# Second attention stage: row maxima spread over the array in two rounded passes, products one unit ahead, values in halves, tail in halves

## The edit

- Maxima: the float32 operands on 16 rows are replaced by a fp32r identity and the negated maxima split into a rounded part and a rounded remainder. Both are multiplied over all 128 rows and accumulated, so each head takes two fp32r matmuls.
- The products of a unit's first two parts are issued one unit ahead; those of unit 0 before the gate rows are transposed. The values of a unit are issued in two halves with other work between them.
- The key tiles with zeroed parity (the masks) are made by GpSimd after the layer norm, not beside it. The gates use banks 4 and 5 instead of 2 and 3.
- A one-column exponential is issued on ScalarE ahead of the units.
- Tail: tiles are normalized one unit earlier, the last two together; growing and adding to x are done in halves of four tiles, the adding by VectorE alone. Before, GpSimd added the first six tiles.

```diff
-    ig, fg, nab, F, a, negM, em, ones = (area(k.SC, 8192 + S * i, S) for i in range(8))
+    ig, fg, nab, F, a, em, ones = (area(k.SC, 8192 + S * i, S) for i in range(7))
...
-    nrm = k.sb("l4_nrm", [P, 4, A_NH])
+    nrm = k.sb("l4_nrm", [P, 4, 2 * A_NH])
+    picks = k.sb("l4_picks", [P, P], F32R)
+    negM = [k.sb(f"l4_negM_{n}", [P, S], F32R) for n in ("hi", "lo")]
+    dummy = k.sb("l4_dummy", [P, 1])
...
+            pool.wait_ge(s["xn_ready"], NT)
             for par in range(2):
                 nc.gpsimd.tensor_scalar(kpar[par], k.ctxT[:], k.parity[:, par:par + 1], float(A_HD) ** -0.5, ALU.mult, ALU.mult
...
-                if i in (5, 7):
-                    squared((i - 5) // 2)
-                    scaled((i - 5) // 2)
+                if i in (4, 6):
+                    squared((i - 4) // 2)
+                    scaled((i - 4) // 2)
             squared(2)
             scaled(2)
             scaled(3)
-            pool.wait_ge(grown, 1)
-            nc.gpsimd.tensor_tensor(k.x[:, 0:6, :], k.x[:, 0:6, :], heads[:, 0:6, :], ALU.add).then_inc(added, 1)
...
-                        last = nc.tensor.matmul(bank[2 + i][32 * b:32 * (b + 1), 0:S], wt[:, c, 16 - 16 * i:48 - 16 * i],
+                        last = nc.tensor.matmul(bank[4 + i][32 * b:32 * (b + 1), 0:S], wt[:, c, 16 - 16 * i:48 - 16 * i],
...
-            for i, r in enumerate((a, em)):
-                pe.wait_ge(rows_ready, i + 1)
-                for c in range(2):
-                    last = nc.tensor.transpose(bank[6 + i][:, c * P:(c + 1) * P], r[:, c * P:(c + 1) * P], k.ident[:])
-                last.then_inc(gT_full, 1)
-                if i == 0:
-                    pe.wait_ge(negm_ready, 1)
-
-            def maxima(n):
-
-                u, j = divmod(n, 4)
-                b, c = divmod(u, 2)
-                wait_slot(pe, exp_done, n, 2)
-                for e in range(2):
-                    row = 32 * b
-                    h = 8 * c + 2 * j + e
-                    last = nc.tensor.matmul(bank[4 + n % 2][:, e * S:(e + 1) * S],
-                                            k.ident[row:row + A_NH, row + h:row + h + 1].to_broadcast([A_NH, P]),
-                                            negM[row:row + A_NH, :], start=True, stop=True)
-                last.then_inc(mb_full, 1)
 
             def products(u, i):
 
@@ -1753,20 +1734,43 @@
                         if par == 1:
                             last.then_inc(qk_full, 1)
 
-            def values(u):
+            pe.wait_ge(keys_ready, 2)
+            products(0, 0)
+            products(0, 1)
+            for i, r in enumerate((a, em)):
+                pe.wait_ge(rows_ready, i + 1)
+                for c in range(2):
+                    last = nc.tensor.transpose(bank[6 + i][:, c * P:(c + 1) * P], r[:, c * P:(c + 1) * P], k.ident[:])
+                last.then_inc(gT_full, 1)
+                if i == 0:
+                    pe.wait_ge(negm_ready, 1)
+
+            def maxima(n):
+
+                u, j = divmod(n, 4)
                 b, c = divmod(u, 2)
-                pe.wait_ge(prod_done, 3 * (u + 1))
-                if u:
-                    pe.wait_ge(sums_ready, u)
-                for half in range(2):
-                    for tc in range(2):
-                        for w in range(4):
-                            h = 4 * half + w
-                            rhs = piece(u, 2)[:, h * P:(h + 1) * P] if tc else piece(u, half)[:, w * S:(w + 1) * S]
-                            last = nc.tensor.matmul(bank[6][32 * w:32 * (w + 1), half * S + tc * P:(half + 1) * S],
-                                                    v1[:, 2 * b + tc, 8 * c + h, :], rhs, start=(tc == 0), stop=(tc == 1))
-                            if half == 1 and tc == 1:
-                                last.then_inc(pv_done, 1)
+                wait_slot(pe, exp_done, n, 2)
+                for e in range(2):
+                    row = 32 * b + 8 * c + 2 * j + e
+                    for part in range(2):
+                        last = nc.tensor.matmul(bank[4 + n % 2][:, e * S:(e + 1) * S], picks[:, row:row + 1].to_broadcast([P, P]),
+                                                negM[part][:], start=(part == 0), stop=(part == 1))
+                last.then_inc(mb_full, 1)
+
+            def values(u, half):
+                b, c = divmod(u, 2)
+                if half == 0:
+                    pe.wait_ge(prod_done, 3 * (u + 1))
+                    if u:
+                        pe.wait_ge(sums_ready, u)
+                for tc in range(2):
+                    for w in range(4):
+                        h = 4 * half + w
+                        rhs = piece(u, 2)[:, h * P:(h + 1) * P] if tc else piece(u, half)[:, w * S:(w + 1) * S]
+                        last = nc.tensor.matmul(bank[6][32 * w:32 * (w + 1), half * S + tc * P:(half + 1) * S],
+                                                v1[:, 2 * b + tc, 8 * c + h, :], rhs, start=(tc == 0), stop=(tc == 1))
+                        if half == 1 and tc == 1:
+                            last.then_inc(pv_done, 1)
 
...
-            pe.wait_ge(keys_ready, 2)
             pe.wait_ge(v1_ready, 1)
             pe.wait_ge(emT_ready, 1)
             for i in range(UN):
-                for j in range(3):
-                    if i + 1 < UN:
-                        maxima(4 * (i + 1) + j)
-                    products(i, j)
+                if i + 1 < UN:
+                    maxima(4 * (i + 1))
+                    maxima(4 * (i + 1) + 1)
+                else:
+                    pe.wait_ge(exp_done, 4 * UN)
+                    pe.wait_ge(heads_ready, 4)
+                products(i, 2)
+                if i:
+                    values(i - 1, 0)
+                if i + 1 < UN:
+                    maxima(4 * (i + 1) + 2)
+                    products(i + 1, 0)
+                    products(i + 1, 1)
+                if i:
+                    values(i - 1, 1)
                 if i + 1 < UN:
                     maxima(4 * (i + 1) + 3)
-                if i:
-                    values(i - 1)
                 if i >= 3:
                     if i > 3:
                         pe.wait_ge(heads_ready, i - 3)
                     turn_sums(i - 3, 7)
-            values(UN - 1)
-            turn_sums(5, 0)
-            turn_sums(6, 1)
-            turn_sums(7, 2)
+            turn_sums(5, 4)
+            values(UN - 1, 0)
+            values(UN - 1, 1)
+            turn_sums(6, 0)
+            turn_sums(7, 1)
...
+            nc.vector.tensor_copy(picks[:], k.ident[:])
...
-            nc.vector.tensor_scalar(negM, nab, -1.0, None, ALU.mult).then_inc(negm_ready, 1)
+            chain.done(nc.vector.tensor_scalar(negM[0][:], nab, -1.0, None, ALU.mult))
+            nc.vector.scalar_tensor_tensor(negM[1][:], nab, -1.0, negM[0][:].bitcast(F32), ALU.mult, ALU.subtract).then_inc(negm_ready, 1)
...
+            def normalize(t, at, tiles=1):
...
+                src = k.psum[:, 512 * at:512 * (at + tiles)].rearrange("p (t h d) -> p t h d", h=A_NH, d=32)
...
-            def grow(n, t0, t1):
-                h = by_head(heads[:, t0:t1, :])
-                g = slice(A_NH * t0, A_NH * t1)
+            def grow(n):
+                h = by_head(heads[:, 4 * n:4 * (n + 1), :])
+                g = slice(4 * A_NH * n, 4 * A_NH * (n + 1))
                 dve.wait_ge(std_ready, n + 1)
-                dve.wait_ge(scaled_ready, 3 + n)
+                dve.wait_ge(scaled_ready, 2 * (n + 1))
                 chain.done(nc.vector.reciprocal(hvar[:, g], hstd[:, g]))
-                nc.vector.tensor_tensor(h, h, hvar[:, g].unsqueeze(2).to_broadcast([P, A_NH * (t1 - t0), A_HD]), ALU.mult
+                nc.vector.tensor_tensor(h, h, hvar[:, g].unsqueeze(2).to_broadcast([P, 4 * A_NH, A_HD]), ALU.mult
                                         ).then_inc(grown, 1)
 
+            def add(n):
+                ts = slice(4 * n, 4 * (n + 1))
+                dve.wait_ge(grown, n + 1)
+                nc.vector.tensor_tensor(k.x[:, ts, :], k.x[:, ts, :], heads[:, ts, :], ALU.add)
+
             for i in range(UN):
-                weigh(i)
-                if i >= 4:
-                    normalize(i - 4, 7)
+                weigh(i, 0)
+                weigh(i, 1)
                 if i in (5, 7):
-                    means((i - 5) // 2)
-                if i == 7:
-                    variances(0)
-            variances(1)
-            normalize(4, 7)
-            normalize(5, 0)
+                    variances((i - 5) // 2)
+                weigh(i, 2)
+                if i >= 3:
+                    normalize(i - 3, 7)
+                if i in (4, 6):
+                    means((i - 4) // 2)
+            normalize(5, 4)
             means(2)
-            normalize(6, 1)
-            normalize(7, 2)
+            grow(0)
+            normalize(6, 0, 2)
             means(3)
             variances(2)
             centered(3)
             variances(3)
-            grow(0, 0, 6)
```

(72 more changed lines are left out.)

## The program it belongs to

```python
x = x + _L2_xattn_ref(_layernorm(x), ctx, ctx, Wi, bi, Wf, bf, ln_scale)     # q = layernorm(x), k = v = ctx

x_ = jnp.concatenate([q, k, v], axis=-1)
ig, fg = x_ @ Wi + bi, x_ @ Wf + bf                     # (b, nh, s, 1) each
log_f = jax.nn.log_sigmoid(fg)
log_f_cum = concatenate([0, cumsum(log_f)])
log_D = where(lower triangle, differences of log_f_cum, -inf) + ig transposed
max_log_D = jnp.max(log_D, axis=-1, keepdims=True)
D = jnp.exp(log_D - max_log_D)                          # s x s, for each of 4 batches and 16 heads
C = (qh @ kh.T) / sqrt(16) * D
Cn = C / (jnp.maximum(jnp.abs(C.sum(-1)), jnp.exp(-max_log_D)) + 1e-6)
h = Cn @ vh
hn = (h - mean(h)) * rsqrt(var(h) + 1e-6) * ln_scale    # over the 16 values of a head
```

## Where the time went without the edit

| | us |
|---|---|
| time, median of 3 runs | 1794.99 (1792.39 to 1797.42) |
| the profiled execution, own time | 1794.66 |
| its span, first to last instruction | 1792.8 |
| TensorE busy in the span | 1587.4 (89%) |
| VectorE busy | 1165.9 (65%) |
| ScalarE busy | 937.1 (52%) |
| GpSimd busy | 595.0 (33%) |
| granted TensorE clock, mean of the span | 0.911 of full speed |

### One profiled run, no edit

How to read it: one execution, slowest core, us unless ns; L and a number is a source line. 1 busy time by engine, 2 the same in 40 slices (tenths; PEclk the granted TensorE clock), 3 DMA queues, 4 the chain that set the end, 5 groups by cost and what they waited for, 6 DMA issues and landing times. The chain is left out here.

```text
span 1792.8 us, 23948 instructions
## 1 busy us (share of the span) xinstructions
PE 1587.4 (89%) x8671; PEld 1212.9 (68%) x8671; DVE 1165.9 (65%) x2387; ACT 937.1 (52%) x1626; POOL 595.0 (33%) x401
## 2 busy tenths in 40 slices
PE   6869989999888898998997894899992999999998
PEld 3546456666654477777775563688881899999997
DVE  5854577767642489899897347555547766666665
ACT  4631345555543588888886552322211566666664
POOL 1000000000001244444444124354530666666664
PEclk9979989999988999899899566799995899999999
DMA  3040100000001000000000400000003111111000
GB/s 136 2 159 0 56 0 1 0 1 1 1 1 71 1 1 1 1 1 1 1 1 29 195 1 1 1 1 1 1 1 120 48 48 48 48 48 48 1 1 24
DMA packets 16548, 49.24 MB, mean 27 GB/s; under 512 B 3880, under 2 KB 4784, under 8 KB 14512
## 3 DMA queue, kind: packets, MB, share of 16 engines
q1 hardware_dynamic: 15280, 47.20, 7.5%
q10 hardware_dynamic: 1152, 0.53, 0.1%
HBM read 46.67 MB, written 1.05 MB: 27 GB/s over the span
## 5 line engine op out<-in xcount | busy, mean ns | idle before, releaser
L2420 DVE SCALAR_TENSOR_TENSOR x_sb<-bank,SC_late_sb,x_sb 128x256 f32<-128x256 f32 x512 | 206.3, 476 | 128.8 <-PE bank L2351 128.8
L2456 POOL TENSOR_TENSOR l_a_lo_sb<-SC_late_sb,l_a_hi_sb 128x512 fp32r<-128x512 f32 x136 | 177.7, 1308 | 63.9 <-ACT SC_late_sb L2441 63.9
L1496 POOL MEMSET ctx_sb<- 90x2048 f32 x1 | 1.8, 1801 | 516.7 <-POOLq L901 516.7
L2436 ACT ACTIVATE SC_late_sb<-bank 128x512 f32<-128x512 f32 x136 | 80.2, 590 | 143.2 <-PE bank L2337 143.2
L2351 PE MATMUL bank<-l_w_hi_sb,l_a_hi_sb 128*128 128x256 f32 x544 | 153.7, 282 | 1.3 <-DVE x_sb L2415 1.3
L2351 PE MATMUL bank<-l_w_hi_sb,l_a_lo_sb 128*128 128x256 f32 x544 | 153.9, 283 | 0.0
L2351 PE MATMUL bank<-l_w_lo_sb,l_a_hi_sb 128*128 128x256 f32 x544 | 153.9, 283 | 0.0
L1510 POOL TENSOR_TENSOR WB_sb<-l_keyexp_sb 128x1035 f32<-128x1035 f32 x32 | 61.5, 1942 | 243.0 <-DVE WB_sb L1451 94.9
L2447 POOL TENSOR_TENSOR l_w_lo_sb<-WA_late_sb,l_w_hi_sb 128x512 fp32r<-128x512 f32 x68 | 88.4, 1302 | 116.7 <-DVE l_w_hi_sb L2373 116.7
L1562 ACT ACTIVATE WA_sb<-bank,l_negm_sb 128x1024 f32<-128x1024 f32 (+1 forms) x96 | 102.5, 1103 | 22.1 <-PE bank L1332 22.1
L2337 PE MATMUL bank<-l_xT_hi_sb,l_w_hi_sb 128*128 128x512 f32 x272 | 107.4, 395 | 0.0
(11 more groups left out here) (396 smaller groups left out, 4252.1 us busy)
## 6 DMA issues: line engine op xcount, KB each, us to landing
WA_late_sb<-experts SPq DMA_DIRECT2D x68, 256.0 KB, 2.6
WB_sb<-l_gu SPq DMA_DIRECT2D x1, 5632.0 KB, 19.5
WB_sb<-l_dn SPq DMA_DIRECT2D x1, 3072.0 KB, 26.3
ctx_sb<-ctx SPq DMA_DIRECT2D x2, 1024.0 KB, 6.7
WB_sb<-l_w SPq DMA_DIRECT2D x2, 1024.0 KB
WA_sb<-l_wq SPq DMA_DIRECT2D x1, 2048.0 KB, 11.7
WA_sb<-l_wo SPq DMA_DIRECT2D x1, 2048.0 KB, 18.1
WB_sb<-l_up_e SPq DMA_DIRECT2D x1, 2048.0 KB, 9.3
```

What stands on the lines that cost most here:

```text
L2420: last = nc.vector.scalar_tensor_tensor(k.x[:, t, :], src[:, m * D:(m + 1) * D], route[:, t, i - R_SHC:i - R_SHC + 1], k.x[:, t, :], ALU.m ...
L2436: nc.scalar.activation(r[:, g % 4, :], bank[g % 4][:], ACT.Relu).then_inc(relu_used, 1)
L2456: nc.gpsimd.tensor_tensor(aT[1][:, i % R_AHEAD, ts], sq[:, g % 4, :], aT[0][:, i % R_AHEAD, ts].bitcast(F32), ALU.subtract).then_inc(a_lo_ ...
```

## Measured

Faster: a run takes 0.94% less time than it did.

| | before | after |
|---|---|---|
| time, median of 3 runs, us | 1794.99 (1792.39 to 1797.42) | 1778.26 (1776.51 to 1778.70) |
| ratio | | 0.9906, 95% interval 0.9888 to 0.9924 |
| span of the profiled execution, us | 1792.8 | 1776.7 |

The kernel became 16.7 us faster; 20 had been forecast, in a range of 1764 to 1787. The stage itself, from its first instruction (GpSimd's sum of gate weights) to the first matmul of the next stage, went from 137.5 to 120.6 us. I cut it at four events that both timelines show. "Exponentials" is from the start of the first to the end of the last, "drain" from there to the end of the last transposes of sums, "tail" from there to the next stage.

What follows compares the result with a forecast made beforehand. TensorE, held by the maxima at clock 0.50, was taken to bound the stage's unit loop, then ScalarE; loop minus 16, start, drain and tail minus 2 each sum to minus 22, taken as 20: 1775 us, range 1764 to 1787.

Steps and rivals of the forecast that it cites:

- The maxima were the load that held TensorE, and on 128 rows the clock would rise: Unit loop: maxima, 51.0 us busy, TensorE's longest demand; two fp32r passes halve each matmul's cost, clock granted mostly afterwards.
- the lost overlap with the products: Unit loop, counted against the gain: maxima on 128 rows can no longer run beside products in other rows; no separate size.
- Then ScalarE is the limit, 65 us: Unit loop: exponentials 55 us, about 60 with copies of sums; span falls from 81 to 65 with waits, minus 16.
- Products ahead help: Behind the last exponential: products issued ahead shorten the drain, minus 2 us.
- The start, 2 us forecast: Before first exponential: 1.28 us table load leaves path, layer norm without GpSimd beside it, one extra VectorE operation: minus 2.
- The tail, 2 us forecast: Tail: GpSimd's 3.42 us addition, which slowed VectorE, goes; half the growing moves forward, VectorE does the adding: minus 2.
- The other side named: Unit loop: clock stays 0.50, 128-row maxima queue without overlap, unit 1 us longer; 1801 us with tail's gain; slower 0.03.
- The doubt that took 2 us off the sum: TensorE's granted clock may flap, so 20 us is taken instead of the sum of 22.

## Looking back

### Why the prediction landed in its range, and which of its steps missed

The forecast was 1775 us (minus 20), the result 1778.26 (minus 16.7, ratio 0.9906 with an interval of 0.9888 to 0.9924). The main cause of the gain is the new maxima (rounded passes on all 128 rows in place of float32 passes on 16) with the higher clock that came with them: put alone into the old kernel they gave 15.3 us (1780.68 against 1795.95), and with the float32 maxima put back alone the changed kernel took 1803.71 us, 25.5 more. In the stage's own timeline this gain does not show where it was forecast, because the new order of TensorE's work took 10 us of it back in the unit loop. The forecast put 16 of its 22 us on that loop; there the exponentials went from 81.1 to 78.5 us only. The difference between the two kernels lies in the start (up to the first exponential, 6.7 us), the tail (from the last transposes of sums to the next stage, 5.2), the loop (all exponentials, 2.6) and the drain between loop and tail (2.4), together 16.9 us of the stage. That the sum still came out near the forecast is luck: the loop fell short by 13.4 us, and the other three parts gave 8.3 us more than was put on them.

- **The maxima were the load that held TensorE, and on 128 rows the clock would rise: held.** With the new maxima alone in the old kernel the exponentials took 68.6 us instead of 81.1 and the kernel 1780.68 us against 1795.95 beside it. Over the exponentials the granted clock is 0.58 of full speed before, 0.79 with the new maxima alone and 0.76 in the changed kernel. A pass did cost half: eight took 2.05 us instead of 3.78, both at 0.50. With the new maxima alone ScalarE worked 4.1 to 5.3 of 10 us while the clock was at 0.50 (1.2 GHz) and over 7 once it was at 0.96 to 1.00 (2.4 GHz, or nearly all of it). The first three units, at the lower clock, took 28.9 us where they had taken 29.1; the last five, at the higher one, 39.6 where they had taken 52.0. So the cheaper passes alone gave next to nothing and the clock gave the gain. That they gave nothing by themselves fits the lost overlap with the products, which the forecast named; no run parts it.
- **"Then ScalarE is the limit, 65 us": failed, and this is the step that missed.** The forecast took the loop as a competition of loads (ScalarE's 60 us against TensorE's) and priced the waits behind products and values at 5 us. The 60 was itself misread: it counted 64 exponentials of 128 columns, where the trace has 48, which makes the exponentials 31.1 + 18.2 = 49.3 us and not 55; and ScalarE is busy for 45.0 us of the old loop, copies included. So an expected loop of 65 us left some 20 us for waits and not 5. In the changed kernel no engine is the limit: over its exponentials TensorE is busy 59.3 us of 78.5 and ScalarE 44.5.

  A unit is one round trip: fourth group of maxima, exponentials, zeroing by GpSimd, weighing by VectorE, last products, half of the values, third group of maxima, products ahead, the other half, fourth group again, 10.1 us long in the middle of the loop. ScalarE waits 37.6 us over all units, where it had waited 36.0. The new order makes it: the third group of maxima now stands behind the last products, and these wait for the weighing of a unit whose exponentials have just ended. Moving that group ahead of them, with nothing else changed, took the last five units from 53.3 to 48.3 us (at a clock of 0.86 against 0.81) and the exponentials from 78.5 to 73.5 (1774.40 us in all); keeping the whole old order with everything else of the change took them to 68.5 us.

  Part of the cost is the clock: with the old order and the new maxima it was 1.00 over the last five units, in the changed kernel 0.81. The fifth unit took 9.50 us at 0.82 in the changed kernel, 7.96 us at 1.00 in the changed kernel with the masks put back beside the norm, and 7.07 us at 1.00 in the old order with the new maxima: by these single profiles 1.5 us go with the clock and 0.9 with the round trip itself.
- **Products ahead help: held only in part.** The drain behind the last exponential got 2.4 us shorter, 2 had been forecast. But with the new maxima and the old order it was also 12.4 us, so the shorter drain is as likely the clock's as the order's. What the new order does give is the earlier normalizing: with all of the change but the order, the tail was 17.3 us instead of 13.0.
- **The start, 2 us forecast, 6.7 measured: right mechanism, too small.** The forecast had the load of the exponential's table (1.28 us) off the path and the layer norm free of GpSimd. The eight normalizations beside GpSimd's masks take 5.65 us, alone 2.67; the addition of the epsilon just before them took 1.46 us beside the masks and 0.17 after; and the transposes follow the normalizations. With the masks put back beside the norm the first exponential came 4.7 us later, at 21.7 us of the stage, and the kernel took 1785.72 us.
- **The tail, 2 us forecast, 5.2 measured: the reason given was the smaller part.** GpSimd's addition of 3.42 us slows VectorE, as forecast: the multiplication beside it took 3.75 us for 512 columns, where 1536 took 1.76. But with growing and adding put back as before, the tail was 14.4 us and not 18.2. Most of the 5.2 us is work moved ahead into the loop by normalizing a unit earlier (4.3 us, 17.3 against 13.0), which the forecast did not count.
- **The other side named (clock stays at 0.50, a unit 1 us longer) did not come.** The unit hardly got shorter either, 9.8 us on average after 10.1. The doubt that took 2 us off the sum, that the clock may flap, was right in kind: between 1015 and 1050 us the clock of the changed kernel, in slices of 5 us, alternates between 0.66 and 1.00. TensorE is busy 2.8 us of 5 in the slices at 1.00 and 4.6 to 5.0 in those at 0.66. With the old order and the new maxima no such alternation follows the rise, so beside the new maxima it comes with the new order; what in it makes the clock fall, no run shows.

The Trainium skill, SBUF — State Buffer, section "SBUF: two separate sides", says that VectorE and GpSimd share a pair of ports, which the instruction that comes first holds until it is done; of VectorE's instructions it names those in a mode that uses both ports, and those with two inputs in SBUF while GpSimd reads SBUF. The multiplication here is of the second kind. The normalizations (407 ns alone, 774 ns beside GpSimd) and the 3.75 us multiplication beside a 3.42 us addition agree with it.

In the kernel before, TensorE has work in all of 1010 to 1050 us and is granted 0.50; the second half of it:

```profile
1030.00:1050.00 20.00, 20.00 (x116) 14.63 (x116) 6.12 (x5) 8.98 (x26) 3.57 (x5) 0.50 0.00 1
```

The Trainium skill, TensorE: Matmul & The Clock Gate, section "Part 1: The HAM clock gate", says that the gate follows how busy TensorE has been and that activity releases it. By busy time alone this stretch would run at 1.00; the trace differs, and the measurement decides: with the same number of maxima on 128 rows instead of 16 the clock rose at about 1030 us, though only after three units at 0.50. The 128-row transposes of sums were not what raised it there, as the first of them came at 1045.4 us; in the kernel before, the rise (0.50 from 1050 to 1055 us, 0.92 from 1055 to 1060) does come with its first transposes at 1055.3 us.

Still open: why the clock stayed at 0.50 for three units more with the new maxima; the share of the row count in the higher clock against that of fp32r (both changed at once, and no run parts them), and how much of each whole time is the part ahead of the stage, which began between 978.8 and 983.9 us in the profiled executions. With all of the change but the new order the stage was 5.5 us shorter than in the changed kernel and the whole only 1.6 us, 1776.64 against 1778.26, so no run shows the new order to cost as much in the whole kernel as in the loop.

### What to carry to other kernels

When a cheaper operation is forecast to hand the limit to the next engine, follow one round of the loop through all engines in their order of issue, and add its links; the sum of each engine's work is only the lower bound. An in-order engine that waits for a fresh result ahead of the work that feeds another engine makes both wait. And try the parts of a change apart: here the new maxima alone gave 15.3 us and the reordering beside them took 10 us of the loop, which the total of 16.7 hides. And take the number of instructions from the row: 64 in place of 48 made ScalarE's load look like the limit.

### What the runs showed of the hardware that I had not expected

- TensorE at 0.50 while busy all of 1010 to 1050 us, with float32 maxima on 16 rows among products on 32 rows and values on 32 columns; in the kernel with the new maxima alone it went to 0.96 and 1.00 from 1030 us on, at a busy time of 9.25 of 10 us, after 20 us at 0.50 with 9.73 of 10.
- A VectorE instruction on 8 columns took 1.46 us beside GpSimd's 3.92 us of masks, and 0.17 us without them, a larger share than the normalizations lost (774 ns against 407). The kernel before, then the kernel after:

```profile
981.11 1.46 DVE L213 TENSOR_SCALAR ln_var_sb<-ln_mv_sb 128x8 f32<-128x8 f32 x1
```

```profile
981.81 0.17 DVE L213 TENSOR_SCALAR ln_var_sb<-ln_mv_sb 128x8 f32<-128x8 f32 x1
```
